# Cross attention: a table for the order of maxima, pieces and turns, and a batch's sums copied out of their bank by ScalarE

**Trace summary.** How to read it: one execution, slowest core, us unless ns; L and a number is a source line. 1 busy time by engine, 2 the same in 40 slices (tenths; PEclk the granted TensorE clock), 3 DMA queues, 4 the chain that set the end, 5 groups by cost and what they waited for, 6 DMA issues and landing times. The chain is left out here.

```text
span 5608.5 us, 168125 instructions
## 1 busy us (share of the span) xinstructions
PE 4687.2 (84%) x72434; PEld 2927.4 (52%) x72434; DVE 3878.7 (69%) x7814; ACT 2923.3 (52%) x4527; POOL 1466.7 (26%) x1189
## 2 busy tenths in 40 slices
PE   4858888889887676999999987888586799999987
PEld 2624555555553453555555553564363355555554
DVE  5547888888874554888888863555554688888883
ACT  2324666666664332666666663215323366666664
POOL 1024444444410103333333310000201333333320
PEclk6668999999998566999999998999766799999998
DMA  3425555555520436666666630540241555666640
GB/s 82 67 65 170 183 156 166 179 159 168 176 89 12 86 50 185 192 188 195 198 199 202 196 99 16 185 154 1 62 72 46 177 184 184 193 189 197 195 130 17
DMA packets 481664, 766.00 MB, mean 137 GB/s; under 512 B 144922, under 2 KB 381882, under 8 KB 468538
## 3 DMA queue, kind: packets, MB, share of 16 engines
q1 hardware_dynamic: 462394, 741.14, 44.5%
q10 hardware_dynamic: 18528, 14.11, 1.1%
HBM read 465.48 MB, written 287.75 MB: 134 GB/s over the span
## 5 line engine op out<-in xcount | busy, mean ns | idle before, releaser
L1295 DVE TENSOR_REDUCE maxima<-ps 100x1 f32<-100x482 f32 (+1 forms) x4608 | 2719.4, 649 | 654.0 <-PE ps L1136 643.2
L1250 ACT ACTIVATE probs<-ps 128x800 f32<-128x800 f32 (+1 forms) x2304 | 1784.9, 834 | 538.8 <-PE ps L1159 536.5
L1136 PE MATMUL ps<-kst,qst 48*100 48x482 bf16 (+1 forms) x4608 | 1256.4, 407 | 147.3 <-DVE maxima L1295 77.0
L1347 POOL TENSOR_TENSOR kparts<-kf,zero 128x512 bf16<-128x512 f32 (+2 forms) x448 | 545.1, 1217 | 1950.9 <-ACT kf L1222 1911.4
L1176 PE MATMUL ps<-probs,vals 128*9 128x100 f32 x36864 | 1039.0, 254 | 6.0 <-ACT probs L1250 1.1
L1176 PEld LDWEIGHTS ps<-probs,vals 128*9 128x9 f32 x36864 | 751.4, 92 | 262.3 <-issue 173.2
L1159 PE MATMUL ps<-qst,kst 51*128 51x100 bf16 x18432 | 698.1, 209 | 48.9 <-ACT probs L1250 24.0
L1136 PEld LDWEIGHTS ps<-kst,qst 48*100 48x100 bf16 x4608 | 402.8, 123 | 607.4 <-DVE maxima L1295 391.6
L1159 PEld LDWEIGHTS ps<-qst,kst 51*128 51x128 bf16 x18432 | 526.9, 97 | 331.3 <-issue 189.1
L1228 ACT ACTIVATE vals<-ps 128x512 f32<-128x512 f32 (+1 forms) x288 | 161.9, 562 | 488.7 <-PE ps L1119 488.7
L1113 PE MATMUL ps<-ctxT,perm_wk_L 128*128 128x512 f32 (+1 forms) x576 | 304.3, 631 | 58.6 <-DVE maxima L1295 32.6
(11 more groups left out here) (260 smaller groups left out, 4521.3 us busy)
## 6 DMA issues: line engine op xcount, KB each, us to landing
kst<-ctx_k_stack SPq DMA_DIRECT2D x96, 2888.0 KB
ctx_k_stack<-kparts SPq DMA_DIRECT2D x192, 541.5 KB
ctx_k_stack<-kparts SPq DMA_DIRECT2D x192, 361.0 KB
ctok<-in_ctx_dram SPq DMA_DIRECT2D x64, 704.0 KB
ctx_k_stack<-kparts SPq DMA_DIRECT2D x192, 180.5 KB
ctx_turned<-ctxT SPq DMA_DIRECT2D x32, 722.0 KB
cT<-ctx_turned SPq DMA_DIRECT2D x32, 722.0 KB, 5.6
ctxT<-ctx_turned SPq DMA_DIRECT2D x32, 722.0 KB
```

What stands on the lines that cost most here:

```text
L1136: nc.tensor.matmul(ps[0:N, at:at + w], g.qst[s][row0:row0 + CROWS, j, :], g.kst[s][row0:row0 + CROWS, j, a:a + w], start=True, stop=True). ...
L1250: nc.scalar.activation(probs[kt % 2][hf][0:kts[kt], :].rearrange("p (k n) -> p k n", k=2), src, ACT.Exp).then_inc(exp_done, 1)
L1295: nc.vector.reduce_max(maxima[:, col:col + 1], ps[0:N, at:at + widths[c]], AX.X).then_inc(m_read, 1)
L1347: return nc.gpsimd.tensor_tensor(out, src, g.zero[0:src.shape[0], 0:1].to_broadcast(list(src.shape)), ALU.add)
```

**Starting point.**

- time, median of 3 runs (lowest, highest): 5607.03 us (5595.89, 5628.0)
- profiled execution, its own time: 5610.3 us
- its span: 5608.5 us
- PE, DVE, ACT, POOL busy, share of the span: 84%, 69%, 52%, 26%
- mean granted TensorE clock: 0.881

**Computes.**

```python
# x: (32, 100, 128), context: (32, 1444, 128), H = 16, hd = 8
q_c = f(x) @ W_qc + b_qc                # L0: f = _ln, L1: none, L3: _ln
kv_c = g(context) @ W_kvc + b_kvc       # L0: g = _ln ("normed"), L1: none ("raw"), L3: none ("kept")
k_c, v_c = jnp.split(kv_c, 2, axis=-1)
...                                     # heads: (B, 16, 100, 8) and (B, 16, 1444, 8)
w = jax.nn.softmax(jnp.einsum('bhqd,bhsd->bhqs', q_c, k_c) * scale, axis=-1)
c_attn_out = jnp.einsum('bhqs,bhsd->bhqd', w, v_c)
```

**Modification.** The fixed pattern (two maxima after the scores, two after the value sums, then the turn and the pieces) is replaced by a table for each of the three kinds of context. It says how many maxima stand after the scores and after the value sums of each `kt`, which pieces stand before (`early`) and after (`late`) the value sums, how many maxima follow each piece, and where ScalarE reads the piece (0: between the two exponentials, 1: after them, 2: between the exponentials of the next `kt`). The turn moves from `kt` 8 to `kt` 7. The copy out of `O_BANK` goes from VectorE, after the third maximum of the next batch, to ScalarE, after the first exponential of the next batch.

```diff
+class Plan:
+    def __init__(self, scores, values, early, late, skips, out):
+        self.scores, self.values, self.early, self.late, self.skips, self.out = scores, values, early, late, skips, out
+    def tiles(self):
+        x, made = 0, []
+        for kt in range(len(self.scores)):
+            for name, n in ([(None, self.scores[kt])] + [p[:2] for p in self.early.get(kt, ())]
+                            + [(None, self.values[kt])] + [p[:2] for p in self.late.get(kt, ())]):
+                made += ([name] if name else []) + list(range(x, x + n))
+                x += n
+        return made
+    def preps(self, kt):
+        return [p for p in self.early.get(kt, ()) + self.late.get(kt, ()) if p[0] != "turn"]
+
+PLANS = {
+    "normed": Plan((2, 0, 2, 2, 2, 0, 2, 1, 1, 0, 0, 2), (2, 2, 1, 1, 2, 2, 2, 1, 2, 2, 2, 1),
+                   {2: (("V2", 2, 1),), 4: (("K0", 2, 1),), 5: (("K1", 2, 1),)},
+                   {0: (("V0", 2, 1),), 1: (("V1", 1, 1),), 2: (("T0", 1, 1), ("T1", 1, 1), ("T2", 2, 1)),
+                    5: (("K2", 1, 1),), 7: (("turn", 0, 1),)}, (5, 6), 3),
+    "raw": Plan((2, 0, 0, 2, 3, 0, 1, 0, 2, 2, 2, 2), (3, 2, 1, 1, 2, 2, 1, 1, 1, 1, 2, 1),
+                {1: (("V0", 1, 0), ("V1", 2, 1)), 2: (("V2", 2, 0),), 5: (("K1", 2, 0),), 7: (("turn", 0, 2),)},
+                {2: (("T0", 1, 1), ("T1", 2, 1)), 3: (("T2", 1, 1), ("K0", 1, 1)), 6: (("K2", 2, 1),)}, (6, 7), 4),
+    "kept": Plan((2, 1, 1, 0, 2, 0, 3, 0, 2, 2, 2, 2), (2, 2, 3, 2, 3, 2, 2, 1, 1, 1, 2, 1),
+                 {1: (("V1", 2, 1),), 3: (("V2", 2, 0),), 7: (("K2", 0, 1), ("turn", 0, 2))},
+                 {0: (("V0", 2, 1),), 3: (("K0", 2, 1),), 5: (("K1", 1, 1),)}, (0, 1), 3),
+}
...
-    TURN_KT = 8
...
-        PREPS = {0: ("V0",), 1: ("V1",), 3: ("V2",), 4: ("K0",), 6: ("K1",), 7: ("K2",)}
...
-        PREPS = {1: ("V0", "V1"), 2: ("V2", "T0"), 3: ("T1", "T2"), 4: ("K0",), 5: ("K1", "K2")}
...
-    place, older = ring_tables([ring_of(kt) for kt in range(KT)], skips=("turn", 46))
+    plan = PLANS[context]
+    tiles = plan.tiles()
+    BEFORE_TURN = len([t for t in tiles[:tiles.index("turn")] if not isinstance(t, str)])
+    place, older = ring_tables(tiles, plan.skips)
...
+        def pe_preps(slot, x, preps):
+            for name, n, place in preps:
+                if name == "turn":
+                    pe_turn_max(slot)
+                else:
+                    pe_prep(slot, name)
+                x = pe_maxima(slot, x, n)
+            return x
+
         def pe_slot(slot):
...
-                pe_max(slot, 4 * kt)
-                pe_max(slot, 4 * kt + 1)
+                x = pe_maxima(slot, x, plan.scores[kt])
+                x = pe_preps(slot, x, plan.early.get(kt, ()))
                 if kt == 0 and before is not None:
                     pe_values(before, KT - 1)
                 if kt and k is not None:
                     pe_values(k, kt - 1)
-                pe_max(slot, 4 * kt + 2)
-                pe_max(slot, 4 * kt + 3)
-                if kt == TURN_KT:
-                    pe_turn_max(slot)
-                for name in PREPS.get(kt, ()):
-                    pe_prep(slot, name)
+                x = pe_maxima(slot, x, plan.values[kt])
+                x = pe_preps(slot, x, plan.late.get(kt, ()))
...
+        def act_out(k):
+            wait(g.act, pv_done, KT * (k.b + 1))
+            nc.scalar.activation(osb[k.s][:, :], ps[:, O_BANK:O_BANK + CH], ACT.Copy).then_inc(o_read, 1)
+
         def act_slot(slot):
-            k, k4 = slot.k(0), slot.k(4)
+            before, k, k4 = slot.k(-1), slot.k(0), slot.k(4)
             for kt in range(KT):
                 if k is not None:
                     act_exp(k, 2 * kt)
+                if kt == 0 and before is not None:
+                    act_out(before)
+                for name, n, place in plan.preps(kt - 1):
+                    if place == 2:
+                        act_prep(slot, name)
+                for name, n, place in plan.preps(kt):
+                    if place == 0:
+                        act_prep(slot, name)
+                if k is not None:
                     act_exp(k, 2 * kt + 1)
-                for name in PREPS.get(kt, ()):
-                    act_prep(slot, name)
+                for name, n, place in plan.preps(kt):
+                    if place == 1:
+                        act_prep(slot, name)
...
-        def dve_out(k):
-            wait(g.dve, pv_done, KT * (k.b + 1))
-
-            nc.vector.tensor_copy(osb[k.s][:, :], ps[:, O_BANK:O_BANK + CH]).then_inc(o_read, 1)
-
         def dve_slot(slot):
...
-                if x == 2 and before is not None:
-                    dve_out(before)
...
-                if x == 4 * TURN_KT + 3 and k1 is not None:
+                if x == BEFORE_TURN - 1 and k1 is not None:
                     dve_negmax(k1)
```

More of the change, by code:

```diff
@@ L961, in k, with ring_tables @@
         return Batch(self.i, u, self.lag)
-def ring_tables(kt_tiles, skips):
+class Plan:
[13 more added lines that the diff above has]
+    "normed": Plan((2, 0, 2, 2, 2, 0, 2, 1, 1, 0, 0, 2), (2, 2, 1, 1, 2, 2, 2, 1, 2, 2, 2, 1),
[3 rows of a table added]
+    "raw": Plan((2, 0, 0, 2, 3, 0, 1, 0, 2, 2, 2, 2), (3, 2, 1, 1, 2, 2, 1, 1, 1, 1, 2, 1),
[5 more added lines that the diff above has]
+}
+def ring_tables(tiles, skips):
     place, at = {}, 0
     order = []
[L969 to L974, removed]
+    for i, tile in enumerate(tiles):
+        if i in skips:
             at += 1
+        place[tile] = at
+        order.append(tile)
+        at += 1
     assert at % 3 == 0
@@ L1007, in cross_attention_phase @@
     Q_SLOTS = ((0, 3), (3, 2), (5, 1))
-    if kept:
-        PREPS = {0: ("V0",), 1: ("V1",), 3: ("V2",), 4: ("K0",), 6: ("K1",), 7: ("K2",)}
-        PREP_INDEX = {"K0": 0, "K1": 1, "K2": 2, "V0": 3, "V1": 4, "V2": 5}
-    else:
-        PREPS = {1: ("V0", "V1"), 2: ("V2", "T0"), 3: ("T1", "T2"), 4: ("K0",), 5: ("K1", "K2")}
-        PREP_INDEX = {"T0": 0, "T1": 1, "T2": 2, "K0": 3, "K1": 4, "K2": 5, "V0": 6, "V1": 7, "V2": 8}
-    ring_of = lambda kt: ([4 * kt, 4 * kt + 1, 4 * kt + 2, 4 * kt + 3] + (["turn"] if kt == TURN_KT else [])
-                          + list(PREPS.get(kt, ())))
-    place, older = ring_tables([ring_of(kt) for kt in range(KT)], skips=("turn", 46))
+    plan = PLANS[context]
+    PREP_INDEX = ({"K0": 0, "K1": 1, "K2": 2, "V0": 3, "V1": 4, "V2": 5} if kept else
+                  {"T0": 0, "T1": 1, "T2": 2, "K0": 3, "K1": 4, "K2": 5, "V0": 6, "V1": 7, "V2": 8})
+    tiles = plan.tiles()
+    assert [t for t in tiles if not isinstance(t, str)] == list(range(MT))
+    BEFORE_TURN = len([t for t in tiles[:tiles.index("turn")] if not isinstance(t, str)])
+    place, older = ring_tables(tiles, plan.skips)
     bank_of = lambda tile: RING + BANK * (place[tile] % 3)
@@ L1180, in pe_values, with pe_maxima @@
             ins.then_inc(pv_done, 1)
+        def pe_maxima(slot, x, n):
+            for t in range(x, x + n):
+                pe_max(slot, t)
+            return x + n
+        def pe_preps(slot, x, preps):
[6 more added lines that the diff above has]
+            return x
         def pe_slot(slot):
             k, before = slot.k(0), slot.k(-1)
+            x = 0
             for kt in range(KT):
@@ L1319, in dve_negmax @@
             nc.vector.tensor_tensor(nparts[:, 2, :], rest, nparts[:, 1, :], ALU.subtract).then_inc(neg_steps, 1)
-        def dve_out(k):
-            wait(g.dve, pv_done, KT * (k.b + 1))
-            nc.vector.tensor_copy(osb[k.s][:, :], ps[:, O_BANK:O_BANK + CH]).then_inc(o_read, 1)
         def dve_slot(slot):
-            before, k1, k4 = slot.k(-1), slot.k(1), slot.k(4)
+            k1, k4 = slot.k(1), slot.k(4)
             for x in range(MT):
                 dve_max(slot, x)
-                if x == 2 and before is not None:
-                    dve_out(before)
                 if x == MT - MAX_A - 1 and k1 is not None:
                     dve_rowmax(k1)
-                if x == 4 * TURN_KT + 3 and k1 is not None:
+                if x == BEFORE_TURN - 1 and k1 is not None:
                     dve_negmax(k1)
@@ L1496, in _ @@
                     act_slot(known(b))
+                act_out(known(B - 1).k(0))
             @block.vector
@@ L1524, in _ @@
                     dve_slot(known(b))
-                dve_out(known(B - 1).k(0))
             @block.gpsimd
```

**Estimate beforehand.** The bound was taken as TensorE and VectorE coupled through three ring banks. Gains of 1.8, 0.85 and 0.8 us a batch, together 3.45 us, over about 31 batches gave 107 us: 5,500 us, range 5,395 to 5,615 us.

**After the run.** Run time stayed within half a per cent, down by 0.4%.

| | before | changed |
|---|---|---|
| median of 13 runs each (lowest, highest) | 5601.95 us (5576.26, 5672.05) | 5575.51 us (5566.27, 5587.62) |
| ratio, 95% interval | | 0.996 [0.9946, 0.9973] |
| profiled execution, its span | 5608.5 us | 5581.9 us |
| mean granted TensorE clock | 0.881 | 0.867 |

A forecast was written before the change was run, and what follows sets the result against it.

The forecast's parts named there:

- Step 1: Cross attentions' inner stretches: the three ring banks couple TensorE and VectorE; maxima between pieces fill each other's waits.
- Step 2: Cross attentions: VectorE's copy of 0.56 us a batch goes to ScalarE, where there are some 12 us of slack.
- Step 3: Inner stretches of the three cross attentions: TensorE's clock read as 0.98 to 1.00, with no term for a change.
- Step 4: TensorE's idle 4.1, 2.5, 2.4 us a batch is the most to gain; 1.8, 0.85, 0.8 us taken in L0, L1, L3.
- The other side: Case for a slower kernel: 0.8 us more a batch over 96 batches, about 5,685 us; slower with chance 0.12.
- The strongest counter-case: At a batch's start ScalarE waits for the last value sums before its second exponential; with held-back scores, 0.8 us a batch.
- The other half of the counter-case: Up to nine maxima in one step hold back the next scores; within the same 0.8 us more a batch.

**Why the prediction was wrong in size.**

**The main cause.** The forecast was 107 us faster (5,500 us); measured were 26 us, a ratio of 0.996 [0.9946, 0.9973]. Most of what is missing lies in the first cross attention (L0), where the phase was 15.6 us longer in the profiled execution instead of 56 us shorter: the new order uncovers two table loads of ScalarE (1.28 us each, around the square root of the layer norm) at the end of every batch, TensorE waits up to 1.6 us, and then runs the start of the next batch at half clock. With the square root replaced by an exponential, so that the loads fall away, the changed kernel took 5489.6 us, 86 us less, and L0 35.86 us a batch instead of 38.73. The same replacement in the kernel before changed next to nothing (5599.6 us, ratio 0.999 [0.9969, 1.0011]).

**Step 1, what bounds the kernel: half right.** The prediction said that TensorE and VectorE are coupled through three ring banks, and that maxima between the pieces (the tiles that prepare later batches) let each engine's surplus fill the other's wait. TensorE's waits for VectorE did fall in all three phases: from 96 to 13 us in L0 (520 to 1640 us), from 58 to 7 us in L1 and from 52 to 18 us in L3. In L1 and L3 the gain came near the forecast size: 0.68 and 0.78 us a batch, where 0.85 and 0.8 were forecast, together 45 us. In L0 it is there too once the loads are gone: the table, with the moved copy, then gains 2.0 us a batch (37.86 to 35.86), forecast 1.8. One reading stood there without a line that shows it: that TensorE waits for a bank in the steps without pieces. The trace of the kernel before bears it out, with waits of 0.17 us at 1208.98 and 0.49 us at 1211.48.

**Step 2, the step that failed: ScalarE has some 12 us of slack in a batch.** The prediction used this to move a copy onto ScalarE, and its gain of 1.8 us a batch in L0 has no term for ScalarE's own work coming onto the path. The 12 us were a mean over the batch. At the end of an L0 batch ScalarE has none: four exponentials, 2.9 us of loads and root, and three more exponentials follow each other without a gap, and the next batch's scores need them. The old order had twelve maxima in the last three steps, the changed one seven, some 3 us of VectorE's work less beside just that stretch of ScalarE. TensorE's waits for ScalarE, 9.4 us in the phase before, rose to 54.6 us, 49.8 of them right behind the loads. What L0 then measured was 38.73 us a batch after 38.22, a loss of 0.5 us instead of the gain of 1.8. The loads themselves could be seen in the trace of the kernel before.

**Step 3, the clock: not in the sum.** The prediction took the clock of 0.98 to 1.00 as given. In L0 it fell to 0.93 over 520 to 1640 us. It fell once in each batch, 28 times between 520 and 1590 us (13 times in the kernel before). Around 1232 us, for one, TensorE had just worked 0.36 us in 2 us, and the next 4 us were granted 0.57. Eight matmuls that nobody reads, put in that hole, with the loads kept, brought the clock back to 0.98 and the kernel to 5529.4 us, 46 us less. The Trainium skill, TensorE: Matmul & The Clock Gate, section Terms, estimates the penalty of throttled time as that time times one minus the clock's share. In the 1120 us window a mean clock of 0.93 instead of 0.98 is 112 us more at half clock (0.05 x 2 x 1120), by that rule an estimate of 56 us; by it the 46 us that the filled hole gave back are in line.

**Step 4, TensorE's idle time as the most that a batch can give.** As a bound this held: the most that came back in a run was 2.36 us a batch in L0 (of 4.1) and 2.19 us in L3 (of 2.4). But another limit stands close to it. In L1 and L3 the commonest step fell by 1.6 and 1.4 us (35.9 to 34.3, 33.4 to 32.0), and the mean by about half of that; the rest was given back in some of the batches. In L1 TensorE now waits 17.7 us in the phase for the transfers of negated maxima, 2.3 us before; with these issued ahead of the return of the sums that wait was gone and L1 took 34.88 us a batch instead of 35.59 (35.13 in the shortest of the other runs with the same L1). In L3 it is SyncE's queue: in one round of 34.97 us it issues transfers for 25.8 us and waits 8.9 us for its own to land, and in the whole phase (950 us) it waits 3.1 us for engines. Only a little shorter is a second path, a ring: keys are there 13.5 us after their load is issued, the first maxima of a batch need them, the turn (the transpose of the row maxima) stands behind those maxima, the transfers of negated maxima behind the turn, the six key writes and the next load behind those. The commonest step of L3 after the change is 32.0 us, and the rounds of the queue are 31.2 to 35.4 us, so the queue left little or no room below that. A run with two key writes less in L3, which are on both paths, took 5528.0 us, 47 us less than the changed kernel, with 32.11 us a batch instead of 33.52; a part of that may be the lighter traffic. A run that moved the return of the sums behind the negated maxima, and thereby 3.2 us into the ring, was 51 us slower than the changed kernel; its queue waited for the negated maxima in every round, 168.4 us in the phase after 0.8 us.

**The other side.** The strongest counter-case was ScalarE waiting at a batch's start for the last value sums, 0.8 us a batch. That wait is there in the changed kernel (38.8 us in L0 over 29 batches, 1.3 us each) but behind the hole, not its cause. With the old order put back in L0 alone and the copy still on ScalarE, the commonest step there is 37.8 us, as before, though TensorE waits for ScalarE behind the copy by some 19 us in the phase. By timing, that kernel (5594.4 us, ratio 0.9983 [0.9959, 1.0007]) is 19 us slower than the changed one in the median, with overlapping intervals, while its profiled execution, the fastest of ten, was 24 us faster. The other half of the counter-case, up to nine maxima in one step that hold back the next scores, doesn't show: ScalarE waited 98.9 us in L0 for scores, after 145.4 us before the change. So whether L0's table as it stands is worth keeping stays open, and the 15.6 us by which L0 grew are a reading of two executions; that the table could be worth 2 us a batch without the loads is shown.

**What to carry to other kernels.**

Slack that a mean over a period shows is not slack at each place in it: before moving filler work away from a stretch, list what the other engines do there without a gap, table loads above all, and who needs their end. The Trainium skill, ScalarE: Activation LUTs, section What ACT_TABLE_LOAD costs, has about 1,283 ns for a load and a drain of about 1,380 ns with each. The trace here agrees with 1.28 us for the load and shows no drain: the exponentials ahead end at 1227.49 us, the first load starts at 1227.50, and the instruction behind each load starts 1.30 us after the load did. What the two loads cost the kernel was from next to nothing (0.36 us a batch) to 2.87 us a batch, by the work that lay beside them. And when an engine is relieved, add up one round of the DMA queue as well, its issues and its waits for its own landings, and then the rings of dependences that go through it: the longest of them sets the next period, and a move that shortens one can lengthen another.

**What the runs showed of the hardware.**

- After 2 us in which TensorE worked 0.36 us its clock was granted at half (1.2 instead of 2.4 GHz), and it fell so once in each batch of L0; the 10 us from 1218, with 9.84 us of work, had run at 1.00. Filling the hole with eight matmuls that nobody reads made the kernel 46 us faster.
- At half clock the 32 value sums of a step took 1.52 us (at 1232.64 us) instead of 0.87 (at 1228.61 us).
- A change of ScalarE to another function and back cost two loads of 1.28 us with no further gap: with the root between them 2.92 us in all.
- The first matmul that needs a load of 2,888 KB of keys started 13.5 us after its issue, while the core's DMA moved 271 GB/s (4930 to 4945 us), and the six small transfers of negated maxima took 4.1 us to issue alone.
